# An attention and expert kernel: the norm's bias put in by ScalarE's copy, and the last block's routed rows made ahead of choosing

## The chip, the cores and the metric

The kernel runs on one core of one Trainium2 chip. The metric is the device time of one execution in microseconds, and the figure for a kernel is the median of its runs. Numbers of the engines come from one profiled execution.

## What is computed

2048 tokens of 128 numbers go through two layers, each added onto its input behind a layer norm. What the change touches is the norm with weight and bias ahead of the query and key projections, and the routed experts' input rows.

```python
x_norm = (x - mu) / jnp.sqrt(var + LN_EPS) * ln_w + ln_b
q = _l2norm(split_heads(x_norm @ Wq))      # 16 heads of 8
k = _l2norm(split_heads(x_norm @ Wk))
v = split_heads(x @ Wv)                     # no weight, no bias
align = jnp.einsum('bhtd,bhsd->bhts', q, k)
resonance = jax.nn.sigmoid((align - THRESH) * SHARP)
collapse = jnp.einsum('bhts,bhsd->bhtd', resonance * gate_q * gate_k, v)
...
x = x + _layernorm(attention)
xn = layernorm(layernorm(x)) * ln_gamma + ln_beta
probs = softmax(xn @ router_w)              # 8 experts, the best 2 for each token
out = sum of comb[:, e] * swiglu(xn, expert e) + swiglu(xn, shared expert)
x = x + _layernorm(out)
```

## The kernel before

Everything is written for the five engines by hand; each engine has its own list of instructions, in the order of the code, and semaphores join them. There is no scheduler.

**Tiles and stages.** Tokens go in four blocks of 512 (`NB` = 4, `TB` = 512, four parts of 128). The setup makes queries, keys and gated values of all blocks. Then come 4 x 64 attention rounds (`ROUNDS`): in one round TensorE makes the scores of four heads (L875), ScalarE takes the sigmoid (L759), and TensorE multiplies by the values (L889). The experts' work of block i-1 in the code's numbering is spread over the rounds of the block behind it; the last block's experts run alone, behind the last round.

**The setup** is ordered by the list `PROLOGUE`, which ScalarE and TensorE both walk. For a block, "tokens" is `turn_hidden` on TensorE (four transposes of `tok` into the PSUM bank `UB`, L820) and `transposed` on ScalarE (one copy of 128x512 from `UB` to `hT`, L697). "project" is `project_qkv` on TensorE: for each of four parts of 128 tokens a pair of fp32 matmuls for the bias (L835: `lnb_all`, the bias repeated for 128 tokens, against `w_qkv`), a pair for the tokens against the weights scaled by the norm's weight (L836: `hT` against `w_scaled`), both into the same 272 columns, and a pair for the values (L837: `hT` against the plain weights, 128 columns). Parts alternate between the PSUM banks `GB` and `OB`, so the third part waits until ScalarE has copied the first (`raw_ready`, L706). ScalarE then squares queries and keys ("square"), DVE makes them units (`unit`), ScalarE makes their high halves ("high", L715), DVE the low ones, GpSimd repeats them (L627), and TensorE turns them ("turn", L855). In blocks 2 and 3 the list puts an attention round and the high halves of the block before between "tokens" and "project", so ScalarE's queue holds two sigmoids and two high copies ahead of the first raw copy. DVE builds `lnb_all` (L1185) and `w_scaled` (L1204) once.

**The end of the last block's attention** is one chain on DVE: `attention_out` (both norms, ending in L1306, which writes `tok`), `expert_in` (scales and shifts the turned tokens, L1315, once TensorE has transposed them), `choose` (takes the two best experts from TensorE's router product, up to `mask`, L1359), `rows_scaled` (the rows to be routed, L1327 and L1328, from `tok` alone), `places` (where each row goes, from TensorE's ranking; slots at L1377, tile numbers at L1381), `rows_split` (high and low halves of the rows, L1333 and L1335). GpSimd's eight scatters (L640) wait for slots and rows; SP loads three tiles' weights as soon as the tile numbers are there, then waits for the scatters, reads the tiles back (L536), and loads the other weights. TensorE works off the two units left over from the block before and the shared expert, then waits for the tiles (L958).

Of the kernel before, what the change touches and what calls it, by code (L numbers as in the profile page):

```python
# [21 lines left out]
P = 128  # L22
T = 2048
D = 128
H = 16
# [4 lines left out]
TB = 512  # L30
SUB = TB // P
NB = T // TB
# [4 lines left out]
NQKV = 3 * D + H  # L37
# [17 lines left out]
ALU = mybir.AluOpType  # L55
# [65 lines left out]
def build(nc, x, wqkv, vecs, consts, ident16, wo, router, gu, down, out):  # L121
    ctx = ExitStack()
    with ctx:
# [3 lines left out]
        def sem(name):  # L127
            return ctx.enter_context(nc.semaphore(name))
# [91 lines left out]
        with ExitStack() as pro_ctx:  # L220
            def scratch(name, shape, dt=F32):
                return pro_ctx.enter_context(nc.sbuf_tensor(name, shape, dt))

            x_sb = scratch("x_sb", [P, ST, D])
            w_qkv = scratch("w_qkv", [P, NQKV])
            w_scaled = scratch("w_scaled", [P, 2 * D + H])
            lnb_all = scratch("lnb_all", [P, P])
            ssq = scratch("ssq", [P, NQK])
            rn = scratch("rn", [P, NQK])
            rn_t = scratch("rn_t", [P, NQK])  # L230
            gk_prod = scratch("gk_prod", [P, H, HD])
            gk_s = scratch("gk_s", [P, SUB * H])
            pwork = scratch("pwork", [P, 12 * TB])
        hT = pwork[:, 0:TB]

        raw = [m.rearrange("p (s n) -> p s n", s=SUB)
# [24 lines left out]
        def col(n):  # L261
            return vec_sb[:, n:n + 1]
# [37 lines left out]
        h_ready = sem("h_ready")  # L300
        hT_mm = sem("hT_mm")
        hT_ready = sem("hT_ready")
        qkv_mm = sem("qkv_mm")
        raw_ready = sem("raw_ready")
        sq_ready = sem("sq_ready")
# [163 lines left out]
        def wait(eng, s, value):  # L469

            if not isinstance(value, int) or value > 0:
                eng.wait_ge(s, value)
# [213 lines left out]
        def _(act):  # L686
# [6 lines left out]
            def transposed(b):  # L693
                act.wait_ge(hT_mm, b + 1)

                wait(act, qkv_mm, b * SUB)
                nc.scalar.activation(hT, UB, ACT.Copy).then_inc(hT_ready, 1)  # L697

            def project(b):
# [108 lines left out]
        def _(pe):  # L808
# [13 lines left out]

            def project_qkv(b, turned):

                pe.wait_ge(hT_ready, b + 1)
                if b == 0:

                    pe.wait_ge(setup, 4)

                wait(pe, qk_copied, 4 * turned)  # L830
                for j in range(SUB):

                    wait(pe, raw_ready, max(b * SUB + j - 1, 0))
                    bank, h, n = (GB, OB)[j % 2], hT[:, j * P:(j + 1) * P], 2 * D + H
                    nc.tensor.matmul(bank[:, 0:n], lnb_all[:], w_qkv[:, 0:n], start=True, stop=False)  # L835
                    nc.tensor.matmul(bank[:, 0:n], h, w_scaled[:], start=False, stop=True)  # L836
                    nc.tensor.matmul(bank[:, n:NQKV], h, w_qkv[:, n:NQKV], start=True, stop=True).then_inc(qkv_mm, 1)  # L837

            def turn_qk(b, projected, tokens):

# [52 lines left out]
            def gate_rows(i, g, readers):  # L893

                free(readers)
                if i == 0 and g == 0:

                    pe.wait_ge(setup, 7)
                nc.tensor.matmul(GB[:], gm_a[:], qT[:, g, :], start=True, stop=False)  # L899
                nc.tensor.matmul(GB[:], gm_b[:], qT[:, g, :], start=False, stop=True).then_inc(gateb_mm, 1)  # L900

# [240 lines left out]
        def _(dve):  # L1142
# [34 lines left out]
            def norms(j0, j1):  # L1177

                stats(link, lambda j: x_sb[:, j0 + j, :], j0, j1 - j0)
                for n in (0, 1):  # L1180
                    variance(link, var12[:, n, j0:j1], j0, j1, n)
                rsqrt(link, var12[:, :, j0:j1], fac12[:, :, j0:j1], fac_t[:, :, j0:j1])
                if j0 == 0:
                    dve.wait_ge(in_const, 3 * 16)
                    v.tensor_copy(lnb_all[:], col(V_LNB).to_broadcast([P, P])).then_inc(setup, 1)  # L1185

                link(v.tensor_tensor(fac2[:, j0:j1], fac12[:, 1, j0:j1], var12[:, 1, j0:j1], ALU.mult))
                link(v.tensor_tensor(fac2[:, j0:j1], fac2[:, j0:j1], fac12[:, 0, j0:j1], ALU.mult))
# [9 lines left out]
            def set_up():  # L1198

                dve.wait_ge(in_qkv, 16)  # L1200
                gk = vec_sb[:, V_GK:V_GK + HD].unsqueeze(1).to_broadcast([P, H, HD])
                link(v.tensor_tensor(gk_prod[:], w_qkv[:, D:2 * D].rearrange("p (h d) -> p h d", d=HD), gk, ALU.mult))
                link(v.tensor_reduce(w_qkv[:, 2 * D:2 * D + H], gk_prod[:], AX_X, ALU.add))
                v.tensor_scalar(w_scaled[:], w_qkv[:, 0:2 * D + H], col(V_LNW), None, ALU.mult).then_inc(setup, 1)  # L1204

            def gate_weights():

                v.tensor_copy(gq16[:, 0:1], col(V_GQ)).then_inc(setup, 1)
                dve.wait_ge(setup, 5)
                link(v.tensor_tensor(gq_parts[:, 0:1], col(V_GQ), gq16[:, 0:1], ALU.subtract))  # L1210
                link(v.tensor_copy(gq16[:, 1:2], gq_parts[:, 0:1]))
                link(v.tensor_tensor(gq_parts[:, 1:2], gq_parts[:, 0:1], gq16[:, 1:2], ALU.subtract))
                link(v.tensor_copy(gq16[:, 2:3], gq_parts[:, 1:2]))
                link(v.tensor_copy(gq_parts[:, 2:5], gq16[:, 0:3]))
                link(v.tensor_scalar(gm_t[:], const_sb[:, C_MA:C_MA + P], gq_parts[:, 2:3], None, ALU.mult))
                v.scalar_tensor_tensor(out=gm_a[:], in0=const_sb[:, C_MB:C_MB + P], scalar=gq_parts[:, 3:4], in1=gm_t[:],
                                       op0=ALU.mult, op1=ALU.add).then_inc(setup, 1)
                v.tensor_scalar(gm_b[:], const_sb[:, C_MA:C_MA + P], gq_parts[:, 4:5], None, ALU.mult).then_inc(setup, 1)
# [56 lines left out]
            def attention_out(i, link):  # L1275

                dve.wait_ge(proj_mm, i)
                sums = []
                for j in range(SUB + 1):

                    if j < SUB:
                        link.count(v.tensor_tensor(tok[:, j, :], GB[:, j * D:(j + 1) * D], vec_sb[:, V_BO:V_BO + D], ALU.add))
                        sums.append(link.n)
                    if j > 0:
                        link.after(sums[j - 1])
                        link.count(v.bn_stats(bst[:, j - 1, :], tok[:, j - 1, :]))
                link.after(link.n)
                dve.memset(pause[:], 0.0).then_inc(proj_read, 1)
                aggregate(link)
                variance(link, s_var, 0, SUB, False)  # L1290
                rsqrt(link, s_var, s_fac, s_t)
                for j in range(SUB):
                    ins = v.tensor_scalar(tok[:, j, :], tok[:, j, :], mv[:, j, 0:1], s_fac[:, j:j + 1], ALU.subtract, ALU.mult)
                    if j < SUB - 1:
                        link.count(ins)
                    else:
                        link(ins)
                dve.wait_ge(in_x1, i * 16)
                link(v.tensor_tensor(x1[i % 2], tok[:], x1[i % 2], ALU.add))
                stats(link, lambda j: x1[i % 2][:, j, :])  # L1300
                if i > 1:
                    unit_part(i - 1, *CARRIED_PARTS[0])
                variance(link, s_var, 0, SUB, True)
                rsqrt(link, s_var, s_fac, s_t)
                for j in range(SUB):
                    ins = v.tensor_scalar(tok[:, j, :], x1[i % 2][:, j, :], mv[:, j, 0:1], s_fac[:, j:j + 1], ALU.subtract, ALU.mult)  # L1306
                    if j < SUB - 1:
                        link.count(ins)
                    else:
                        ins.then_inc(n2_ready, 1)  # L1310

            def expert_in(i):

                dve.wait_ge(n2_mm, i)
                v.tensor_scalar(xnT, GB[:], scale(S_GAM), scale(S_BET), ALU.mult, ALU.add).then_inc(xn_ready, 1)  # L1315
# [8 lines left out]
            def rows_scaled(i, link):  # L1324

                rows = [grow[:, n, :].unsqueeze(1).to_broadcast([P, SUB, D]) for n in (0, 1)]
                link(v.tensor_tensor(xa, tok[:], rows[0], ALU.mult))  # L1327
                link(v.tensor_tensor(xa, xa, rows[1], ALU.add))  # L1328
# [277 lines left out]
                rounds(i, True)  # L1606
            collapse(NB - 1, NG - 1)
            attention_out(NB, link)
            expert_in(NB)
            choose(NB, link)  # L1610
            rows_scaled(NB, link)
            places(NB, link)
            rows_split(NB)
            for u, part in CARRIED_PARTS[1:-LAG]:
                unit_part(NB - 1, u, part)
                if u == NU - 2 and part == 0:
# [72 lines left out]
```

## Time and profile before

| | us |
|---|---|
| median of three runs | 707.93 |
| the three runs | 705.41, 707.93, 708.19 |
| the profiled execution | 705.83 |
| its span, first to last instruction | 703.6 |
| TensorE busy | 610.5 (87%) |
| ScalarE busy | 566.1 (80%) |
| DVE busy | 408.3 (58%) |
| GpSimd busy | 138.8 (20%) |

The profile is of one execution. Busy shares are averages over stages with different limits: in the rounds TensorE and ScalarE are both nearly always busy, in the first 80 us and behind 596 us neither is. An engine's name with "ld" is TensorE's weight load; a pair "x2" of fp32 matmuls is one product in the code. Idle time ahead of an instruction stands in brackets with what ended it.

### The profile page before, as it was taken

Reading aid. Unit: us, or ns where it says so; the run is one execution under the profiler, and the core shown is the slowest. Engines: PE = TensorE matmul, PEld = TensorE weight load, DVE = VectorE, ACT = ScalarE, POOL = GpSimd, SP = SyncE. Lnnn points to the kernel's source line nnn. Section 1 sums busy time; section 2 is a strip of 40 time slices with the busy share of each in tenths; the row PEclk is TensorE's granted clock in tenths of the full one; section 3 lists DMA queues with packets and bytes.
Section 4 is the critical chain, followed back from the end, with each engine's and each line's share of the span. In section 5 each row is a group of like instructions: output and inputs, shape, how many; then the busy total and the mean of one; then the engine's idle time right before and its main releaser. Section 6 shows DMA issues by size and latency. Waiting matters only on the chain.

```text
span 703.6 us, 15281 instructions
## 1 busy us (share of the span) xinstructions
PE 610.5 (87%) x5928; PEld 256.3 (36%) x5928; DVE 408.3 (58%) x1105; ACT 566.1 (80%) x664; POOL 138.8 (20%) x131
## 2 busy tenths in 40 slices
PE   3587999999999999999999999999999999256960
PEld 2453211112322344442333444423334444156850
DVE  6875284940452454537744656477446564785996
ACT  1578899999899999989989999899899998023630
POOL 1123000000013212200324322003243220030413
PEclk9889999999999999999999999999999999767995
DMA  8600001540015344430353445303544443047922
GB/s 321 251 31 31 31 9 20 232 150 1 8 53 177 116 121 133 142 98 11 99 151 134 135 131 143 112 11 99 143 135 122 136 135 116 0 152 254 391 74 56
DMA packets 47638, 82.02 MB, mean 117 GB/s; under 512 B 5456, under 2 KB 25168, under 8 KB 47568
## 3 DMA queue, kind: packets, MB, share of 16 engines
q1 hardware_dynamic: 45088, 76.31, 33.4%
q0 software_dynamic: 2048, 4.20, 2.1%
q8 instruction: 47, 0.77, 0.4%
q10 hardware_dynamic: 432, 0.54, 0.3%
q14 instruction: 23, 0.19, 0.1%
HBM read 64.59 MB, written 16.45 MB: 115 GB/s over the span
## 4 chain that ended last, share of the span: by engine, by line
PE 72%; DVE 10%; issue 6%; ACT 4%; POOL 3%; DMA 2%; SPq 0%; POOLq 0%; DVEq 0%
PE AV L889 37%; PE GB L963 14%; PE S L875 7%; PE UO L875 3%; PE GB L910 2%; ACT res L759 2%; DVE gate_q L1566 1%; DVE coll L1273 1%; POOL y_tok L654 1%; PE GB L958 1%; PE UO L855 1%; POOL xs_dram L640 1%; POOL res L654 1%; PE GB L835 1%; PE GB L899 1%
## 5 line engine op out<-in xcount | busy, mean ns | idle before, releaser
L759 ACT ACTIVATE res<-S 128x1024 f32<-128x1024 f32 x348 | 349.5, 1067 | 23.1 <-PE S L875 11.2
L889 PE MATMUL AV<-res,vg 128*8 128x512 f32 x2048 | 304.2, 595 | 1.8 <-DVE coll L1273 1.8
L759 ACT ACTIVATE res<-UO 128x1024 f32<-128x1024 f32 x164 | 175.4, 1070 | 8.3 <-PE S L875 6.7
L666 POOL TENSOR_TENSOR work<-work 128x512 f32<-128x512 f32 x46 | 58.4, 1270 | 266.2 <-DVE work L1407 265.9
L875 PE MATMUL S<-qT,kT 32*128 32x512 f16 x696 | 104.0, 387 | 2.7 <-ACT res L759 2.2
L1390 DVE TENSOR_SCALAR work<-GB,scl 128x512 f32<-128x512 f32 x55 | 44.5, 809 | 63.2 <-PE GB L963 62.3
L963 PE MATMUL GB<-xT,gu_ring 128*128 128x128 f16 x1044 | 74.0, 221 | 6.0 <-DVE gate_q L1566 2.3
L875 PEld LDWEIGHTS S<-qT,kT 32*128 32x128 f16 x696 | 25.8, 91 | 144.0 <-ACT res L759 91.8
L733 ACT ACTIVATE work<-work,scl 128x512 f32<-128x512 f32 x64 | 46.8, 732 | 28.7 <-DVE work L1390 28.7
L640 POOL DMA_INDIRECT xs_dram<-xrow,slot x32 | 32.3, 1008 | 188.7 <-issue 145.6
L963 PEld LDWEIGHTS GB<-xT,gu_ring 128*128 128x128 f16 x1044 | 59.1, 98 | 25.8 <-issue 17.4
L875 PE MATMUL UO<-qT,kT 32*128 32x512 f16 x328 | 63.6, 385 | 0.0
L889 PEld LDWEIGHTS AV<-res,vg 128*8 128x8 f32 x2048 | 36.7, 87 | 72.7 <-ACT res L759 30.4
L1407 DVE SCALAR_TENSOR_TENSOR work<-work,scl,GB 128x512 f32<-128x512 f32 x45 | 33.6, 746 | 27.5 <-PE GB L963 27.3
L1419 DVE TENSOR_TENSOR hid_lo<-work,hid_hi 128x512 f16<-128x512 f32 x64 | 44.1, 689 | 2.6 <-ACT hid_hi L749 1.0
L1566 DVE TENSOR_SCALAR gate_q<-GB 128x512 f32<-128x512 f32 x16 | 11.0, 689 | 51.2 <-PE GB L900 51.2
L875 PEld LDWEIGHTS UO<-qT,kT 32*128 32x128 f16 x328 | 15.4, 91 | 67.3 <-ACT res L759 45.6
L963 PE MATMUL GB<-dn_ring,hid_hi 128*128 128x128 f16 x320 | 31.4, 220 | 3.0 <-issue 1.6
L1273 DVE TENSOR_TENSOR coll<-AV,gate_q 128x512 f32<-128x512 f32 x16 | 11.0, 689 | 36.5 <-PE AV L889 36.5
L1427 DVE COPY xT<-GB 128x256 f16<-128x256 f16 x45 | 12.8, 290 | 32.9 <-PE GB L958 30.1
L963 PE MATMUL GB<-dn_ring,hid_lo 128*128 128x128 f16 x160 | 28.9, 219 | 0.0
L654 POOL DMA_INDIRECT y_tok<-ys_dram,slot x24 | 23.2, 965 | 25.6 <-DMA ys_dram<-work 19.8
(258 smaller groups left out, 688.0 us busy)
## 6 DMA issues: line engine op xcount, KB each, us to landing
gu_ring<-gu_dram SPq DMA_DIRECT2D x48, 512.0 KB, 3.4
dn_ring<-dn_dram SPq DMA_DIRECT2D x52, 256.0 KB, 2.9
work<-in_gu SPq DMA_DIRECT2D x8, 512.0 KB, 10.6
gu_dram<-gu_ring SPq DMA_DIRECT2D x8, 512.0 KB, 2.7
kT<-gu_dram SPq DMA_DIRECT2D x8, 512.0 KB, 5.2
ys_dram<-work SPq DMA_DIRECT2D x45, 64.0 KB, 2.7
work<-in_down SPq DMA_DIRECT2D x8, 256.0 KB, 11.0
dn_dram<-dn_ring SPq DMA_DIRECT2D x8, 256.0 KB, 2.9
```

Source lines behind the costliest of these rows:

```text
L640: nc.gpsimd.indirect_dma_start(xs_dram, bass.IndirectOffsetOnAxis(ap=slot[:, i % 2, n:n + 1], axis=0), xrow[:, n % SUB, :], None).then_inc ...
L654: nc.gpsimd.indirect_dma_start((y_last if late(i) else y_tok)[:, n // SUB, n % SUB, :], None, ys_dram[i % 2], bass.IndirectOffsetOnAxis(ap ...
L666: nc.gpsimd.tensor_tensor(hid[u % 2], prod[u % 2], sg[u % 2], ALU.mult).then_inc(hid_ready, 1)
L733: nc.scalar.activation(sg[c % 2], gate_c[c % 2], ACT.Silu if silu_whole(i, c) else ACT.Sigmoid, scale=scale(S_SIG)).then_inc(sg_ready, 1)
L759: nc.scalar.activation(res[:, k % 2, 2 * half:2 * half + 2, :].rearrange("p h t -> p (h t)"), score_banks(i, k, half).rearrange("p h t -> ...
L875: mm = nc.tensor.matmul(banks[:, j % 2, :], kT[r, g, s * P:(s + 1) * P], qT[r, g, :], start=True, stop=True)
L889: mm = nc.tensor.matmul(AV[32 * j:32 * j + HD, :], vg[:, s, G * g + j, :], res[:, k % 2, j, :], start=s == 0, stop=s == ST - 1)
L963: mm = nc.tensor.matmul(bank, w, v, start=first and n == 0, stop=last and n == 2)
L1273: v.tensor_tensor(coll[:, g, :], AV[:], gate_q[:], ALU.mult).then_inc(coll_ready, 1)
L1390: v.tensor_scalar(gate_c[u % 2], gate_bank(i, u), scale(S_HI), scale(S_LO), ALU.min, ALU.max).then_inc(gate_clipped, 1)
L1407: v.scalar_tensor_tensor(out=prod[u % 2], in0=gate_c[u % 2], scalar=scale(S_PROD), in1=up_bank(i, u), op0=ALU.mult, op1=ALU.mult).then_inc ...
L1419: v.tensor_tensor(hid_lo[:, n % LAG], hid[u % 2], hid_hi[:, n % LAG], ALU.subtract).then_inc(hid_split, 1)
```

## The change

In the setup, the norm's weight and bias no longer go through the weights. ScalarE copies the turned tokens twice: first to a new tile `normT`, with the norm's weight as scale and its bias as bias (both read from `vec_sb`), then to `hT` as before. TensorE multiplies `normT` by the plain weights for queries and keys and `hT` for the values; the four pairs of bias matmuls of each block are gone, and so are `lnb_all`, `w_scaled` and the two DVE operations that made them. TensorE starts a block's projection on `normT_ready` and waits for `hT_ready` only ahead of the first values product.

Behind the last round, `rows_scaled` stands ahead of `expert_in`, and `rows_split` ahead of `choose`; the other three blocks keep their order.

```diff
-                nc.scalar.activation(hT, UB, ACT.Copy).then_inc(hT_ready, 1)
+                nc.scalar.activation(normT[:], UB, ACT.Identity, scale=col(V_LNW), bias=col(V_LNB)).then_inc(normT_ready, 1)
+                nc.scalar.activation(hT, UB, ACT.Copy).then_inc(hT_ready, 1)
...
-                pe.wait_ge(hT_ready, b + 1)
+                pe.wait_ge(normT_ready, b + 1)
...
-                    nc.tensor.matmul(bank[:, 0:n], lnb_all[:], w_qkv[:, 0:n], start=True, stop=False)
-                    nc.tensor.matmul(bank[:, 0:n], h, w_scaled[:], start=False, stop=True)
-                    nc.tensor.matmul(bank[:, n:NQKV], h, w_qkv[:, n:NQKV], start=True, stop=True).then_inc(qkv_mm, 1)
+                    nc.tensor.matmul(bank[:, 0:n], normT[:, r], w_qkv[:, 0:n], start=True, stop=True)
+                    if j == 0:
+                        pe.wait_ge(hT_ready, b + 1)
+                    nc.tensor.matmul(bank[:, n:NQKV], hT[:, r], w_qkv[:, n:NQKV], start=True, stop=True).then_inc(qkv_mm, 1)
...
-                    v.tensor_copy(lnb_all[:], col(V_LNB).to_broadcast([P, P])).then_inc(setup, 1)
...
-                v.tensor_scalar(w_scaled[:], w_qkv[:, 0:2 * D + H], col(V_LNW), None, ALU.mult).then_inc(setup, 1)
...
             attention_out(NB, link)
+            dve.wait_ge(n2_ready, NB)
+            rows_scaled(NB, link)
             expert_in(NB)
+            rows_split(NB)
             choose(NB, link)
-            rows_scaled(NB, link)
             places(NB, link)
-            rows_split(NB)
```

TensorE's queue at the start of the setup, before: the turning of block 0 (`UO`, from `tok`) and the first two parts of its projection, into `GB` and `UO`.

```order
L820 MATMUL UO<-const_sb,tok 128x128 x4
L835 MATMUL GB<-w_qkv,lnb_all 128x272
L836 MATMUL GB<-w_scaled,pwork 128x272
L837 MATMUL GB<-w_qkv,pwork 128x128
L835 MATMUL UO<-w_qkv,lnb_all 128x272
L836 MATMUL UO<-w_scaled,pwork 128x272
L837 MATMUL UO<-w_qkv,pwork 128x128
```

The same place now (`pwork` is where `hT` lies).

```order
L821 MATMUL UO<-const_sb,tok 128x128 x4
L836 MATMUL GB<-w_qkv,normT 128x272
L839 MATMUL GB<-w_qkv,pwork 128x128
L836 MATMUL UO<-w_qkv,normT 128x272
L839 MATMUL UO<-w_qkv,pwork 128x128
```

Two products a part are left of three. ScalarE's queue in block 2, before: the copy of the turned tokens, the two sigmoids of the first round, the high halves of block 1, and the first raw copies.

```order
L697 ACTIVATE pwork<-UO 128x512
L759 ACTIVATE res<-S 128x1024 x2
L715 ACTIVATE pwork<-coll 128x64x8 x2
L706 ACTIVATE pwork<-GB 128x400
L706 ACTIVATE pwork<-UO 128x400
```

The same place now.

```order
L697 ACTIVATE normT<-UO,vec_sb 128x512
L698 ACTIVATE pwork<-UO 128x512
L760 ACTIVATE res<-S 128x1024 x2
L716 ACTIVATE pwork<-coll 128x64x8 x2
L707 ACTIVATE pwork<-GB 128x400
L707 ACTIVATE pwork<-UO 128x400
```

One copy more stands ahead of the sigmoids. DVE's queue behind the last norm, before: the tokens, `expert_in`, and from the mask on the two row operations (`work` holds the rows, `grow` the scales).

```order
L1306 TENSOR_SCALAR tok<-work,mv,small 128x128 x4
L1315 TENSOR_SCALAR work<-GB,scl 128x512
L1340 COPY logit<-GB 128x32
...
L1359 TENSOR_TENSOR mask<-hot 128x32
L1327 TENSOR_TENSOR work<-tok,grow 128x512
L1328 TENSOR_TENSOR work<-work,grow 128x512
L1366 TENSOR_TENSOR full<-GB,const_sb 128x32
...
L1381 TENSOR_SCALAR tile_e<-tilef 128x15
L1333 CAST xrow<-work 128x4x128
L1335 TENSOR_TENSOR xrow<-work,xrow 128x4x128
```

The same place now.

```order
L1306 TENSOR_SCALAR tok<-work,mv,small 128x128 x4
L1327 TENSOR_TENSOR work<-tok,grow 128x512
L1328 TENSOR_TENSOR work<-work,grow 128x512
L1315 TENSOR_SCALAR work<-GB,scl 128x512
L1333 CAST xrow<-work 128x4x128
L1335 TENSOR_TENSOR xrow<-work,xrow 128x4x128
L1340 COPY logit<-GB 128x32
...
L1359 TENSOR_TENSOR mask<-hot 128x32
L1366 TENSOR_TENSOR full<-GB,const_sb 128x32
```

The four row operations now stand around `expert_in`, and nothing is left between the mask and `places`, nor behind it.

## Rows read from the trace of the kernel before

**Rows 1.** The page's chain that ended last, shares of the span by line.

```profile
PE AV L889 37%; PE GB L963 14%; PE S L875 7%; PE UO L875 3%; PE GB L910 2%; ACT res L759 2%; DVE gate_q L1566 1%; DVE coll L1273 1%; POOL y_tok L654 1%; PE GB L958 1%; PE UO L855 1%; POOL xs_dram L640 1%; POOL res L654 1%; PE GB L835 1%; PE GB L899 1%
```

**Rows 2.** The chain by pieces, block 0's projection: start, length in us, what.

```profile
12.57 1.27 PE GB L835 x2
13.85 0.91 PE GB L836 x2
...
15.18 0.70 PE UO L835 x2
...
16.56 0.46 PE GB L835 x2
...
18.88 0.51 ACT pwork L706
```

**Rows 3.** The same chain, DVE ahead of block 0's tokens.

```profile
9.01 0.23 DVE lnb_all L1185
```

**Rows 4.** Groups by line: ScalarE copies of 128x512; busy us, mean ns | idle before.

```profile
L733 ACT ACTIVATE work<-work,scl 128x512 f32<-128x512 f32 x64 | 46.8, 732 | 28.7 <-DVE work L1390 28.7
...
L749 ACT ACTIVATE hid_hi<-work 128x512 f16<-128x512 f32 x18 | 11.1, 619 | 0.4 <-DVE work L1400 0.4
...
L697 ACT ACTIVATE pwork<-UO 128x512 f32<-128x512 f32 x4 | 2.4, 593 | 10.3 <-PE UO L820 10.3
```

**Rows 5.** Timeline, ScalarE, high halves of block 0: start, us, engine line op.

```profile
26.35 1.15 ACT L715 ACTIVATE pwork<-pwork 128x512 f16<-128x512 f32 x2
```

**Rows 6.** Timeline, ScalarE in block 2.

```profile
36.52 0.60 ACT L697 ACTIVATE pwork<-UO 128x512 f32<-128x512 f32 x1 [1.22 <-PE UO L820]
37.06 1.94 ACT L759 ACTIVATE res<-S 128x1024 f32<-128x1024 f32 x2
38.88 1.15 ACT L715 ACTIVATE pwork<-coll 128x512 f16<-128x512 f32 x2
...
43.13 0.50 ACT L706 ACTIVATE pwork<-UO 128x400 f32<-128x400 f32 x1 [0.64 <-PE UO L837]
```

**Rows 7.** Timeline, TensorE behind stops in the setup.

```profile
21.01 0.72 PE L835 MATMUL GB<-w_qkv,lnb_all 128*128 128x272 f32 x2 [1.53 <-ACT pwork L697]
...
53.05 0.73 PE L835 MATMUL GB<-w_qkv,lnb_all 128*128 128x272 f32 x2 [0.17 <-ACT coll L706]
...
59.96 1.93 PE L855 MATMUL UO<-id,pwork 128*128 128x128 f16 x16 [2.07 <-ACT y_tok L725]
```

**Rows 8.** Windows of 1 us: busy PE, PEld, DVE, ACT, POOL, granted clock, DMA share, GB/s.

```profile
60.00:61.00 1.00, 1.00 (x10) 0.86 (x11) 0.86 (x5) 0.73 (x1) 0.00 (x0) 0.50 0.00 0
...
632.00:633.00 1.00, 0.00 (x0) 0.00 (x0) 0.31 (x2) 0.91 (x2) 0.76 (x1) 1.00 1.04 404
```

**Rows 9.** Timeline behind the last round, all engines.

```profile
611.89 1.12 DVE L1306 TENSOR_SCALAR tok<-work,mv,small 128x128 f32<-128x128 f32 x4
...
614.28 0.81 DVE L1315 TENSOR_SCALAR work<-GB,scl 128x512 f32<-128x512 f32 x1 [1.27 <-PE GB L924]
...
619.21 0.68 DVE L1327 TENSOR_TENSOR work<-tok,grow 128x512 f32<-128x512 f32 x1
...
619.71 0.25 PE L948 MATMUL GB<-mask,id 128*128 128x8 f16 x4
...
620.66 0.19 DVE L1366 TENSOR_TENSOR full<-GB,const_sb 128x32 f32<-128x32 f32 x1
...
622.55 0.17 DVE L1377 CAST slot<-slotf 128x8 uint32<-128x8 f32 x1
...
623.79 0.69 DVE L1335 TENSOR_TENSOR xrow<-work,xrow 128x512 f16<-128x512 f32 x1
...
625.25 1.18 POOL L640 DMA_INDIRECT xs_dram<-xrow,slot  x1 [15.01 <-DVE xrow L1335]
...
638.88 0.61 PE L958 MATMUL S<-id,work 128*128 128x128 f16 x4 [7.44 <-DMA work<-xs_dram]
```

**Rows 10.** The chain by pieces, landing of the last scatter.

```profile
634.33 2.23 DMA xs_dram<-xrow,slot
```

More of the change, by code:

```diff
@@ L225, in build @@
             w_qkv = scratch("w_qkv", [P, NQKV])
-            w_scaled = scratch("w_scaled", [P, 2 * D + H])
-            lnb_all = scratch("lnb_all", [P, P])
             ssq = scratch("ssq", [P, NQK])
@@ L233, in build @@
             pwork = scratch("pwork", [P, 12 * TB])
+            normT = scratch("normT", [P, TB])
         hT = pwork[:, 0:TB]
@@ L302, in build @@
         hT_ready = sem("hT_ready")
+        normT_ready = sem("normT_ready")
         qkv_mm = sem("qkv_mm")
@@ L823, in project_qkv @@
             def project_qkv(b, turned):
-                pe.wait_ge(hT_ready, b + 1)
+                pe.wait_ge(normT_ready, b + 1)
                 if b == 0:
-                    pe.wait_ge(setup, 4)
+                    pe.wait_ge(setup, 3)
                 wait(pe, qk_copied, 4 * turned)
@@ L833, in project_qkv @@
                     wait(pe, raw_ready, max(b * SUB + j - 1, 0))
-                    bank, h, n = (GB, OB)[j % 2], hT[:, j * P:(j + 1) * P], 2 * D + H
-                    nc.tensor.matmul(bank[:, 0:n], lnb_all[:], w_qkv[:, 0:n], start=True, stop=False)
-                    nc.tensor.matmul(bank[:, 0:n], h, w_scaled[:], start=False, stop=True)
-                    nc.tensor.matmul(bank[:, n:NQKV], h, w_qkv[:, n:NQKV], start=True, stop=True).then_inc(qkv_mm, 1)
+                    bank, r, n = (GB, OB)[j % 2], slice(j * P, (j + 1) * P), 2 * D + H
+                    nc.tensor.matmul(bank[:, 0:n], normT[:, r], w_qkv[:, 0:n], start=True, stop=True)
+                    if j == 0:
+                        pe.wait_ge(hT_ready, b + 1)
+                    nc.tensor.matmul(bank[:, n:NQKV], hT[:, r], w_qkv[:, n:NQKV], start=True, stop=True).then_inc(qkv_mm, 1)
             def turn_qk(b, projected, tokens):
@@ L896, in gate_rows @@
                 if i == 0 and g == 0:
-                    pe.wait_ge(setup, 7)
+                    pe.wait_ge(setup, 6)
                 nc.tensor.matmul(GB[:], gm_a[:], qT[:, g, :], start=True, stop=False)
@@ L1202, in set_up @@
                 link(v.tensor_tensor(gk_prod[:], w_qkv[:, D:2 * D].rearrange("p (h d) -> p h d", d=HD), gk, ALU.mult))
-                link(v.tensor_reduce(w_qkv[:, 2 * D:2 * D + H], gk_prod[:], AX_X, ALU.add))
-                v.tensor_scalar(w_scaled[:], w_qkv[:, 0:2 * D + H], col(V_LNW), None, ALU.mult).then_inc(setup, 1)
+                v.tensor_reduce(w_qkv[:, 2 * D:2 * D + H], gk_prod[:], AX_X, ALU.add).then_inc(setup, 1)
             def gate_weights():
                 v.tensor_copy(gq16[:, 0:1], col(V_GQ)).then_inc(setup, 1)
-                dve.wait_ge(setup, 5)
+                dve.wait_ge(setup, 4)
                 link(v.tensor_tensor(gq_parts[:, 0:1], col(V_GQ), gq16[:, 0:1], ALU.subtract))
```

## The prediction

> **What bounds the kernel now.** I read the page's chain by line first, then the chain piece by piece, the timeline of both ends of the span, and the windows for the granted clock. The chain by line [rows 1] is TensorE through almost all of the span: the AV matmuls of the 256 attention rounds alone are 37%. The change touches neither a round nor an expert unit; it touches the setup ahead of the rounds (0 to 80 us) and the end of the last block's attention (613 to 625 us). So only two questions count: how much earlier the rounds start, and how much earlier the last block's rows are in DRAM. Between 80 and 600 us the chain stays on TensorE with short DVE pieces, so I let an earlier start pass through unchanged.
>
> In the setup each block of 512 tokens goes one way: TensorE turns it, ScalarE copies it out of PSUM (L697), TensorE projects it, ScalarE copies four raw results, squares them, and DVE makes units. In block 0 the chain runs down the projecting matmuls themselves [rows 2]. At the end, DVE is the chain from 596 us on, then GpSimd's eight scatters, and TensorE stands still 7.44 us for the tiles [rows 9]. That stop hides everything TensorE does between 622 and 632 us, so what DVE hands to GpSimd earlier is worth its full time there.
>
> **Setup, what goes.** Four pairs of L835 in each of four blocks. In block 0 the chain gives the removed work as 0.91 (the second pair at the low clock, since the first matmul's 0.36 of latency stays with whichever comes first), 0.70, 0.46 and again 0.46 [rows 2]: 2.53 us. A part comes back: the clock rises in this trace while the second pair of L835 runs (0.70 is one matmul at each level), after 2.6 us of unbroken matmuls, and that will not come sooner because there are fewer of them. So about 0.46 us of what is left moves to the low clock, and I count -2.1. The copy L1185 on DVE held the chain for at most 0.23 us [rows 3]; what stands behind it overlaps its end, so -0.1. The scaling of the weights (L1204) was followed by the statistics of the other blocks, off the chain.
>
> **Setup, what comes.** One more ScalarE copy a block, and TensorE now waits for the new one, with a scale and a bias read from SBUF. The plain copy takes 0.593. The nearest row for operands read per partition is L733, 0.732 against 0.619 for the plain L749 of the same size [rows 4]: 0.11 for one such operand. Ends: 0.60 if they cost nothing, 0.82 for two at 0.11; I take 0.77, so +0.17 where TensorE waits. [...]
>
> The second copy (hT) runs beside the first matmul pair, which takes 1.27 us with its latency at the low clock and 0.72 at the full one [rows 2, 7]; hT is needed only behind it, 0.6 us later. It is hidden. If it were not, each block would lose at most 0.6.
>
> Block 0: -2.1 - 0.1 + 0.17 = -2.0.
>
> Block 1: its projection is not what the next step waits for. high(0) starts at 26.35 [rows 5], when DVE's units of block 0 and the last raw copy of block 1 are both just done. Afterwards the projection of block 1 loses another 4 x 0.46 and ends some 0.8 us before the units. So nothing more is gained: 0.
>
> Block 2: here ScalarE is late next. Counted in the times of before: the new copy from 36.52 to 37.29, hT to 37.80, two sigmoids to 39.65 (they started at 37.06), high(1) 1.15 to 40.75, the first raw copy to 41.16 [rows 6]. The third part of the projection writes the bank which that copy reads, so TensorE now stops there, and starts at 41.21: 0.95 with latency and 0.68 for the last two parts, last copy from 42.86. Before it was 43.13 [rows 6]: only -0.27 of the 1.8 us that the matmuls lose.
>
> Block 3 has the same order, and there TensorE waited for the first raw copy already (0.17 us, ahead of 53.05 [rows 7]). ScalarE's work ahead of that copy grows by 0.60 for hT and 0.17 for the new copy, with a step of 0.02; behind it two pairs of 0.46 go: 0.79 - 0.92 = -0.13.
>
> From there the setup is ScalarE's, in the same order as before. Setup: -2.0 - 0.3 - 0.1 = -2.4. Ends: -2.9 if the new copy costs what the old one did, -1.1 by the first rival.
>
> **The last block.** Two DVE operations of 0.69 (L1327, L1328) move ahead of L1315, and two (L1333, 0.42; L1335, 0.69) ahead of choosing [rows 9]. (a) Tokens are done at 613.02. Two operations of 0.70 with a step of 0.03 end at 614.48, L1315 started at 614.28 when TensorE had turned: it is 0.22 late, and all behind it. (b) The splitting falls into the 1.9 us in which TensorE routes: free; without that cover it would cost 1.1. (c) Between the mask and L1366, L1327 and L1328 go. They ended at 620.63, TensorE's ranking at 619.96, so L1366 can start at 620.00 instead of 620.66: -0.66, with (a) -0.44. (d) GpSimd waited for L1335, done at 624.48, and issued 0.77 later. Now the last thing is L1377, done at 622.72 - 0.44 = 622.28: -2.20. SP's queue is moved by (c) alone: its three weight loads wait for the tile numbers.
>
> (e) The scatters now run under those weight loads. Before, the last one was issued at 634.33, with the weights already in, and landed in 2.23 [rows 10]; until 633 the DMA moved 404 GB/s [rows 8]. The last is now issued at 632.13, while weights flow to about 633.0. Bounds: nothing, or 0.9 if its rows wait for the end of that stream. I take +0.3, since only the last tenth of the scatters' time lies there. Last block: -2.2 + 0.3 = -1.9; ends -1.3 and -2.2. Behind it everything (tiles, weights from the fourth on, units, gather) hangs on the landing and moves with it.
>
> **Sum:** -2.4 - 1.9 = -4.3 us. The profiled execution took 705.83 (span 703.6), so its like would take 701.5. That execution is near the low end of the timed ones (705.41, 707.93, 708.19). The middle of the four is 706.9, and I predict 706.9 - 4.3 = 702.6.
>
> **Rivals.**
> [...]
> 2. The scatters wait for the weight stream: last block -0.44 - 0.9 (the moved tile numbers, and what the emptier DMA gives back), total -2.4 - 1.3 = -3.7, so 703.2. For: 404 GB/s. Against: the scatters are issued one each 1.26 us and were already under that stream before.
> 3. The setup's gain is absorbed before the rounds are over, by something that does not move (weights from HBM, SP's saves). Then only -1.9 is left, 705.0. Against: no such wait in the chain.
> [...]
> 5. That the change does not do what it says: the order of instructions shows both parts in place, so this is left without a chance.
>
> **Numbers.** Forecast 58%; rival 1 20%, rival 2 10%, rival 3 8%, rival 4 4%. About 0.5% (3.5 us) is what a measurement here can tell from no change. Faster by more than that: nearly all of the forecast (55), a part of rivals 1 and 2 (12): 0.67; within: 0.30; slower: 0.03. Range: from the forecast with both terms at their best end (-5.1) on a fast execution down to 700.2, up to rival 3 with a slow one, 705.9.
>
> **What would show it.** Setup: the last raw copy of block 0 at about 16.8 instead of 18.88, high(0) near 24.4, the last raw copy of block 3 2.4 us earlier than it was, and TensorE waiting for a raw copy in the middle of blocks 2 and 3. The new copy's mean between 0.60 and 0.82. Granted clock 1.00 at 50 to 54 us. Last block: L1315 0.2 late against L1306, GpSimd's first scatter 10.0 us behind the end of L1306 (12.2 before), the landing of the last scatter at most 0.5 longer. The prediction is wrong if the rounds start less than 1.5 us earlier or the tiles' turning less than 1.3 us earlier than the setup alone explains.

## The result and the profile after

The changed kernel's median is 703.17 us in six executions (701.72 to 705.43), the kernel before beside it 707.02. The ratio is 0.9949, with a 95% interval of 0.9934 to 0.9964: 3.6 us faster (2.5 to 4.7). The forecast was 702.6. The profiled execution took 703.3, its span 701.1 against 703.6.

The forecast lies within the interval, yet this one profile does not divide it as the prediction did. The two parts can be measured apart, from the same instruction in each trace. L1306, the last block's final norm, started at 611.62, against 611.89 in [rows 9]: all the setup gave in this execution is 0.27 us, where 2.4 were forecast. From the start of L1306 to the end of the span it was 89.5 us, against 91.7: 2.2 us, where 1.9 were forecast.

First ScalarE's copies, by the groups of lines (busy us, mean ns of one, idle before). They answer to [rows 4].

```profile
L734 ACT ACTIVATE work<-work,scl 128x512 f32<-128x512 f32 x64 | 46.9, 732 | 27.4 <-DVE work L1390 27.4
...
L697 ACT ACTIVATE normT<-UO,vec_sb 128x512 f32<-128x512 f32 x4 | 3.1, 774 | 10.3 <-PE UO L821 10.3
L698 ACT ACTIVATE pwork<-UO 128x512 f32<-128x512 f32 x4 | 2.3, 587 | 0.0
```

The copy with scale and bias takes 0.774, as forecast (0.77).

Then the chain through block 0's projection (start, length in us, what), which answers to [rows 2].

```profile
14.46 0.91 PE UO L836 x2
15.37 0.43 PE UO L839 x2
15.79 0.91 PE GB L836 x2
16.70 0.43 PE GB L839 x2
17.13 0.54 PE UO L836 x2
17.66 0.23 PE UO L839 x2
17.90 0.02 issue
17.92 0.51 ACT pwork L707
```

A pair of 272 columns takes 0.91 at the low clock and 0.46 at the high one: in block 1 the steps from one instruction to the next show both, 0.91 from 21.43 us at a granted 0.50 and 0.46 from 24.05 at 1.00. In this stretch the level is read off these lengths alone, because the column of the granted clock has 1.00 from 8 to 20 us in every profile here, low pairs or not. One window of 1 us out of it (the clock is the third column from the right):

```profile
16.00:17.00 1.00, 1.00 (x5) 0.84 (x4) 0.86 (x5) 0.33 (x1) 0.00 (x0) 1.00 1.06 408
```

So what the clock does in block 0 does not show in an execution's mean granted clock either. The third part of the projection still ran low, where in the profile of before [rows 2] the second saw the rise. So the last raw copy is at 17.92 instead of the 16.8 that was expected, 1.0 earlier than before and not 2.1.

Blocks 2 and 3 in TensorE's timeline (start, length, line, operation, what ended the idle time before).

```profile
36.38 1.28 PE L836 MATMUL GB<-w_qkv,normT 128*128 128x272 f32 x2 [0.32 <-ACT normT L697]
37.87 1.11 PE L836 MATMUL UO<-w_qkv,normT 128*128 128x272 f32 x2
40.12 1.27 PE L836 MATMUL GB<-w_qkv,normT 128*128 128x272 f32 x2 [0.70 <-ACT pwork L707]
41.61 1.11 PE L836 MATMUL UO<-w_qkv,normT 128*128 128x272 f32 x2
...
53.84 0.73 PE L836 MATMUL GB<-w_qkv,normT 128*128 128x272 f32 x2 [1.75 <-ACT coll L707]
```

The stops in the middle are where the prediction put them, each ended by a raw copy: 0.70 in block 2, and 1.75 in block 3, where it had been 0.17 [rows 7]. But block 2 ran at the low clock to its end, with a granted 0.50 in every window from 28 to 44 us. Three windows of 1 us:

```profile
22.00:23.00 1.00, 1.00 (x5) 0.88 (x4) 0.90 (x4) 0.18 (x1) 0.00 (x0) 0.50 1.05 406
...
41.00:42.00 1.00, 1.00 (x4) 0.83 (x4) 1.00 (x3) 0.14 (x1) 1.00 (x3) 0.50 0.00 0
...
64.00:65.00 1.00, 0.78 (x8) 0.22 (x10) 0.97 (x3) 1.00 (x2) 0.00 (x0) 0.50 0.00 0
```

In the profile of before the same three windows have a granted 1.00. From the new copy's start to the start of the last raw copy, block 2 took 7.64 us; before it took 6.61 [rows 6].

```profile
35.55 0.78 ACT L697 ACTIVATE normT<-UO,vec_sb 128x512 f32<-128x512 f32 x1 [1.22 <-PE UO L821]
...
43.19 0.50 ACT L707 ACTIVATE pwork<-UO 128x400 f32<-128x400 f32 x1 [0.83 <-PE UO L839]
```

That took back what block 0 had gained: the new copy of block 2 was 0.97 earlier than the old one, the last raw copy 0.06 later.

Last, the end, timeline of all engines, answering to [rows 9].

```profile
611.62 1.11 DVE L1306 TENSOR_SCALAR tok<-work,mv,small 128x128 f32<-128x128 f32 x4
...
614.22 0.81 DVE L1315 TENSOR_SCALAR work<-GB,scl 128x512 f32<-128x512 f32 x1
...
615.09 1.88 PE L933 MATMUL GB<-rws,work 128*128 128x8 f32 x8 [1.12 <-DVE work L1315]
615.40 0.69 DVE L1335 TENSOR_TENSOR xrow<-work,xrow 128x512 f16<-128x512 f32 x1
...
619.93 0.19 DVE L1366 TENSOR_TENSOR full<-GB,const_sb 128x32 f32<-128x32 f32 x1 [0.70 <-PE GB L950]
621.83 0.17 DVE L1377 CAST slot<-slotf 128x8 uint32<-128x8 f32 x1
622.28 1.02 POOL L640 DMA_INDIRECT xs_dram<-xrow,slot  x1 [12.31 <-DVE slot L1377]
...
623.61 1.22 POOL L640 DMA_INDIRECT xs_dram<-xrow,slot  x1 [0.30 <-issue]
...
636.62 0.61 PE L960 MATMUL S<-id,work 128*128 128x128 f16 x4 [6.73 <-DMA work<-xs_dram]
```

Against L1306's start, L1315 is 0.21 late (2.60 instead of 2.39), L1366 0.46 early (8.31 instead of 8.77), GpSimd's first scatter 2.70 early (10.66 instead of 13.36). The landing of the last scatter, in the chain by pieces, answers to [rows 10]:

```profile
631.48 2.94 DMA xs_dram<-xrow,slot
```

It takes 0.71 longer than before, and the tiles' turning is 1.99 early on the same clock (25.00 us behind L1306's start instead of 26.99).

### The profile page after: what moved, and what is told of

Same layout as the page of the kernel before. It is cut to its first block, busy times and chain, and to the rows that moved or that the text cites. A ratio compares the mean times of both kernels' runs of the same rounds, so it can differ in the third digit from the quotient of the medians.

```text
span 701.1 us, 15219 instructions
## 1 busy us (share of the span) xinstructions
PE 608.6 (87%) x5896; PEld 252.7 (36%) x5896; DVE 408.1 (58%) x1103; ACT 568.6 (81%) x668; POOL 138.4 (20%) x131
## 4 chain that ended last, share of the span: by engine, by line
PE 73%; DVE 9%; issue 7%; ACT 4%; POOL 3%; DMA 3%; SPq 0%; POOLq 0%; DVEq 0%
PE AV L891 38%; PE GB L965 15%; PE S L877 7%; PE UO L877 3%; PE GB L912 2%; ACT res L760 2%; DVE gate_q L1566 1%; DVE coll L1273 1%; POOL y_tok L654 1%; POOL xs_dram L640 1%; PE GB L960 1%; PE GB L836 1%; POOL res L654 1%; DMA ys_dram<-work 1%; PE UO L857 1%
```

## The experiments

**The parts alone.** The first kernel undoes the end's part:

```diff
             attention_out(NB, link)
-            dve.wait_ge(n2_ready, NB)
-            rows_scaled(NB, link)
             expert_in(NB)
-            rows_split(NB)
             choose(NB, link)
+            rows_scaled(NB, link)
             places(NB, link)
+            rows_split(NB)
```

> The setup's part of the change alone; the end keeps the order of before. [...] Theory C (clock: the matmuls are gone, and what is left of them runs slower in some executions): the gain differs between executions, 0 to 2.4 us, median near -1.5, and goes with the granted clock of the setup. Theory S (ScalarE's added copy eats the gain whatever the clock): always about -0.2 us, whatever the clock. Rival to both, that the setup gives its full -2.4 and the profiled execution was an odd one: -2.4 us in nearly all executions.

Measured: 705.19 against 707.25, ratio 0.9974 (0.9962 to 0.9986): -1.8 us (-1.0 to -2.7). That rules out "always -0.2". The full 2.4 lies within the interval, but the twelve executions divide by their mean granted clock. Six have 0.941 to 0.950 and average 706.1; six have 0.953 to 0.955 and average 705.0. Against the 707.3 that the kernel before averages beside them, the second six gain 2.3, close to the full 2.4, and the first six 1.2. The kernel before has 0.953 to 0.958 in every one of the executions beside these experiments.

The second puts the end's part into the kernel before (the same lines the other way round).

> The end's part alone; the setup is that of before. In the profile of the changed kernel SP read the tiles 2.14 us earlier and the turning of block 3 was only 0.28 us earlier, so the end's own share is -1.9 there. Theory: -1.9 us (-1.6 to -2.3), the last scatter landing about 0.7 us later than the 2.23 us of before because it is issued under the weight stream. Rival (scatters wait for the weight stream to end): -1.3 or less. Rival (the emptier DMA and an earlier gather give more than is moved): -2.5 or more.

Measured: 705.36 against 707.25, ratio 0.9972 (0.9960 to 0.9984): -2.0 us (-1.1 to -2.8), the forecast's term. The last scatter lands in 2.38 here, 0.15 more than before, where 0.7 was expected.

Its profile shows something else. Its setup is that of before, instruction by instruction, but in the chain block 0 goes like this:

```profile
15.36 0.91 PE UO L835 x2
16.27 0.91 PE UO L836 x2
17.18 0.43 PE UO L837 x2
17.60 0.91 PE GB L835 x2
18.51 0.57 PE GB L836 x2
19.08 0.22 PE GB L837 x2
...
20.48 0.51 ACT pwork L706
```

By these lengths the clock rose in the third part (0.91, then 0.57), not in the second as in [rows 2] (0.70), and the last raw copy comes 1.6 us later, from the same code. Block 2 took 7.54 here and 6.61 in the profile of before, so block 2 could run longer in the setup of before as well. L1306 starts at 614.06, 2.2 us later than in the profile of before. So the moment of the rise is not tied to the kernel's work alone, and two single profiles can't be compared in the setup to better than about 2 us.

**The copy by itself.** Each product with `normT` is made twice:

```diff
                     nc.tensor.matmul(bank[:, 0:n], normT[:, r], w_qkv[:, 0:n], start=True, stop=True)
+                    nc.tensor.matmul(bank[:, 0:n], normT[:, r], w_qkv[:, 0:n], start=True, stop=True)
```

> The setup's part with the saved work put back: each product of normT and the query and key weights is made twice, so TensorE has as many matmuls as before, and only ScalarE's second copy is added. The output is unchanged. It prices the added copy by itself. By the sum: block 0 +0.2, block 1 about +0.2, block 2 and 3 up to +0.79 each, the ScalarE work ahead of the first raw copy: +1.5 to +2.0 us against the kernel before. If the copy lies beside other work (its cover holds everywhere): +0.3 at most. The difference to the setup's part alone is then what the removed matmuls are worth: 2.5 to 4 us if they are on the chain, under 1 us if ScalarE bounds the setup.

Measured: 707.76 against 707.25, ratio 1.0010 (0.9997 to 1.0022): +0.7 us (-0.2 to +1.6). The expected 1.5 to 2.0 is mostly missed; the copy costs less than a plain count of it. The difference to the setup's part alone is 2.5 us, at the lower end of what was expected if the removed matmuls are on the chain. This run also says what brings the executions with a lower clock. It has the added copies and TensorE's full work, and its twelve executions have mean clocks of 0.953 to 0.960, none lower. The setup's part alone has the same copies and less work, and six of its twelve lie at 0.950 or below. So it is the removed matmuls, and not the added copies, that bring them.

**The copy to hT.**

```diff
-                nc.scalar.activation(normT[:], UB, ACT.Identity, ...).then_inc(normT_ready, 1)
-                nc.scalar.activation(hT, UB, ACT.Copy).then_inc(hT_ready, 1)
+                nc.scalar.activation(normT[:], UB, ACT.Identity, ...).then_inc(hT_ready, 1)
...
-                    nc.tensor.matmul(bank[:, n:NQKV], hT[:, r], w_qkv[:, n:NQKV], ...)
+                    nc.tensor.matmul(bank[:, n:NQKV], normT[:, r], w_qkv[:, n:NQKV], ...)
```

> The changed kernel without ScalarE's second copy: the values are projected from normT too, so they carry the norm's weight and bias, which the reference's values don't; the rest is the same. It prices the copy to hT. The prediction's walk has it in front of the first raw copy in blocks 2 and 3 and hidden in 0 and 1: blocks 2 and 3 then each end up to 0.6 us earlier: -0.8 to -1.2 against the changed kernel. If ScalarE's queue has room there: 0 to -0.3.

Measured: 701.66, beside 702.75 for the changed kernel (next experiment) and 706.42 for before: 1.1 us less by the medians, 1.9 by the ratios (0.9922, 0.9897 to 0.9947, against 0.9949, 0.9929 to 0.9969). The intervals overlap, so by the times alone the size is open. The traces agree with the walk: from the new copy to the first raw copy it is 3.53 us in block 2 and 3.64 in block 3 here, 4.00 in both with the second copy. ScalarE's queue has no room for it there.

**The changed kernel once more.** No edit.

> The changed kernel itself once more, beside the others of this comparison. The setup's part alone measured -0.26% and the end's part alone -0.28%. If the two are independent: -0.54%, 703.4. If the profile of the changed kernel (setup worth only 0.2 us) was typical: -2.1 us, 705.1.

Measured: 702.75 against 706.42, ratio 0.9949 (0.9929 to 0.9969), -3.6 us (-2.2 to -5.0). The parts alone, -1.8 and -2.0, add up to it within their intervals. Of the thirteen executions of the changed kernel, seven have a mean clock of 0.943 to 0.949 and average 704.0, six have 0.953 to 0.957 and average 702.3. This profile (0.957) is one of the second kind: block 2 takes 6.24 us from the new copy to the last raw copy (36.08 to 42.32), 0.37 less than in the profile of before. 0.27 was forecast. Block 2 alone does not make the kind, though: in the profile of the setup's part alone it took 7.65, at a mean clock of 0.953.

**The stops filled.** Products that nobody reads go where TensorE waits:

```diff
+                wait(pe, raw_ready, max(b * SUB - 1, 0))
+                for _ in range(3):
+                    nc.tensor.matmul(GB[:, 0:D], ident, ident, start=True, stop=True)
                 pe.wait_ge(normT_ready, b + 1)
...
+                    if j == 2 and b >= 2:
+                        for _ in range(2):
+                            nc.tensor.matmul(UB[:, 0:2 * D], normT[:, 0:P], w_qkv[:, 0:2 * D], start=True, stop=True)
                     wait(pe, raw_ready, max(b * SUB + j - 1, 0))
```

> The changed kernel with products that nobody reads: three of 128 columns while TensorE waits for normT in each block, two of 256 columns where it waits for the first raw copy in blocks 2 and 3. Theory C: the clock rises sooner or falls less often; against the changed kernel -0.5 to -1.5 us and a higher granted clock between 16 and 45 us. Theory S: no gain, 0 to +0.3 us, since ScalarE is late whatever TensorE does.

Measured: 702.24 against 707.25; ratio 0.9947 (0.9927 to 0.9967), the same as the changed kernel's, so on the average the expected 0.5 to 1.5 is not shown. The eleven executions lie 5.9 us apart, further than those of any kernel above: four with a clock of 0.945 or 0.946 take 705.9 to 706.3, seven with 0.955 to 0.958 take 700.4 to 704.1. The fill does not stop the bad case from happening, and the two cases differ by about 4 us.

More fill: ahead of block 0's turning, in the stop for the last block's norms, and in the one for the tiles.

```diff
+            def idle_work(bank, count):
+                for _ in range(count):
+                    nc.tensor.matmul(bank[:, 0:3 * P], id16[:, 0:P], id16[:], start=True, stop=True)
...
+                if b == 0:
+                    idle_work(UB, 19)
...
             unit_part(NB - 1, *CARRIED_PARTS[0], [])
+            idle_work(S[:, 3, :], 60)
             pe.wait_ge(proj_read, NB)
...
+                if u == 0:
+                    idle_work(S[:, 3, :], 28)
                 turn_tiles(NB, u, [])
```

> The kernel with filled stops (702.24, -5.0 us), with more products nobody reads: 19 of 384 columns ahead of block 0's turned queries, 60 where TensorE waits for the last block's norms, 28 where it waits for the first tile. [...] If the fill runs over its stop, slower.

Measured: 699.74 against 706.42, ratio 0.9901 (0.9879 to 0.9924), 7.0 us faster than before. The author's estimate for full speed behind all these stops was 2.5 to 4 us less than the filled kernel's 702.24, about 699. From 28 to 44 us the granted clock is 1.00, where the profiles of the changed kernel without this fill had 0.50 for most of it. The tiles' turning ran high too (granted 1.00 from 633 us, 0.40 us instead of 0.61). The routing did not gain: the last tokens' turning ran high (granted 1.00 at 610 us) and the routing behind the next stop low (0.50 from 612 us).

```profile
610.18 0.63 PE L938 MATMUL GB<-const_sb,tok 128*128 128x128 f32 x4 [1.91 <-DVE tok L1321]
612.39 1.87 PE L945 MATMUL GB<-rws,work 128*128 128x8 f32 x8 [1.58 <-DVE work L1330]
```

The same kernel again:

> The most filled kernel again, beside the others of this comparison: -6.7 us against the kernel before (-0.99%) as the last time. The sum of its parts would be: the filled projections -1, the norms' stop -1.5, the tiles' stop and block 0's turning the rest.

699.76 against 706.88, ratio 0.9917 (0.9884 to 0.9949), seven executions from 696.6 to 705.7. In its profile the low stretch ahead of block 2 is back in part, at 0.50 from 33 to 36 us. It is the fastest version here, by its medians twice, but also the one with the widest spread.

**Which fill it is.** The first has only the 60 products, the second only the 28.

> The changed kernel with 60 products of 384 columns, which nobody reads, in the stop in which DVE does the last block's norms, and no other fill. [...]

> The changed kernel with 28 such products where TensorE waits for the first tiles, and no other fill. [...] Rival: the weights (three tiles early, the rest behind the tiles) bound the first units: 0 to -0.5.

Measured: 702.51 and 702.94 against 706.88, ratios 0.9939 (0.9925 to 0.9953) and 0.9942 (0.9928 to 0.9955). Against the changed kernel's 0.9949 that is nothing that can be told. The author had estimated 1.3 to 1.7 us for the first, with its turning (1.09) and routing (1.88) at full speed, and 1 to 2 for the second, with the first units behind the tiles at full speed. Neither came. In the first the turning took 0.72 instead of 1.09, but the routing 1.87 as before, at a granted 0.50 from 613 us, and it reached the scatters no sooner. In the second the tiles' turning was still 0.61, at a granted 0.50 from 636 us. Neither stop explains the most filled kernel's gain alone; what is left is the setup (19 products and the small ones together) or all of them at once. That was not tried apart. Its two profiles put a part on each side of the last norm: the norm (L1306, here L1321) starts at 608.92 and 609.84, against 611.62 and 610.75 in the changed kernel's two, and from there to the end it is 87.9 and 87.6 us, against 89.5 and 89.3.

**The kernel before with the same fill** (without the products in the middle of blocks 2 and 3):

> The kernel before with the fill of the most filled kernel, except the two products in the middle of blocks 2 and 3, for which it has no stop. The difference to the most filled kernel is what the change is worth with TensorE's clock high in setup and end. By the prediction's terms without clock: block 0 four pairs of 0.46, less 0.1, plus 0.17; blocks 2 and 3 -0.4; end -1.9: -4.1 us. If the change's worth does not depend on the clock: the measured -3.6.

Measured: 704.62 against 706.88, ratio 0.9968 (0.9953 to 0.9984). The most filled kernel beside it is 4.9 us less by the medians, 3.6 by the ratios. Both answers that were set against each other (4.1 and 3.6) lie within that; it stays open whether the change is worth more with the clock high.

**The weight stream and the scatters.**

```diff
-                    for t in range(3):
-                        load_weights(i, t)
+                    load_weights(i, 0)
                     for n in range(3):
                         load_tiles(i, n)
+                    for t in (1, 2):
+                        load_weights(i, t)
```

> The changed kernel, but SP issues the weights of one tile ahead of the reading back of the tiles instead of three; the other two follow behind it. It asks whether the weight stream delays the last scatter. The changed kernel's last scatter landed in 2.94 us, 2.23 before. If the stream is the cause: 2.2 here, the tiles read back 0.7 us earlier. The weights of tiles 1 and 2 then come late, so the time may still be worse: -0.7 to +2 us. If the stream is not the cause: 2.9 again.

The chain by pieces of this kernel, at the last scatter:

```profile
630.62 2.23 DMA xs_dram<-xrow,slot
...
632.86 2.27 DMA work<-xs_dram
```

2.23, as before the change, where the changed kernel's two profiles had 2.94 and 2.59. That is what was expected if the stream of weights delays the landing, by 0.4 to 0.7 us there. It is the profile of one execution. The others fit, but with a wide spread: all four with the end's order of before have 2.23; of the nine with the new order and three weight loads ahead one has 2.23 too (the filled stops), the others 2.38 to 3.74, with a mean of 2.71 for the nine. The time did not gain: 703.09, ratio 0.9950 (0.9934 to 0.9966). From the start of L1306 to the end of the span it took 89.9 us, the changed kernel 89.5 and 89.3: what the tiles gained, the later weights took back.

## Why the prediction was nearly right, and where it was not

**The sum:** -4.3 was forecast, -3.6 measured in both comparisons. The changed kernel is faster, at the edge of what counted as more than no change (0.51%). By one of the prediction's own signs it missed: it called itself wrong if the rounds start less than 1.5 us earlier, and the last raw copy of block 3 came 0.12 earlier in the first profile (55.51 against 55.63) and 1.05 in the second. That sign asked of single profiles what they can't tell, since the setup of before itself had this copy at 55.63 and at 57.75.

**The end, -1.9:** measured -2.0 alone. (a) L1315 late by 0.22: 0.21. (b) The splitting is free under the routing: L1335 ended at 616.1, the routing at 617.0. (c) -0.44: -0.46. (d) -2.20 was too small. GpSimd's first scatter came 2.70 earlier, because it now starts 0.28 behind the end of the DVE instruction that it waits for, not 0.77 as it did behind L1335; the profiles of the parts alone have the same two figures. Why the latency differs was not tried. (e) +0.3 was too small as well: the last landing took 0.4 to 0.7 more in the changed kernel's profiles, and from the first scatter to the last it was 9.20 instead of 9.08. The two misses nearly cancel: that -1.9 came out is in part luck.

**The setup, -2.4:** measured -1.8 (-1.0 to -2.7); -2.3 in the executions with the higher mean clock and -1.2 in the others. The new copy's price (+0.17 where TensorE waits) was right in each of four copies. Blocks 2 and 3 were right where the clock was as before: block 2 -0.37 for -0.27, and block 3 took 6.24 us instead of 6.49 from the copy to the last raw copy, -0.25 for -0.13. The hidden copy to hT is on ScalarE's path in blocks 2 and 3, as the walk had it.

The step that failed is block 0's -2.1: "the clock rises in this trace while the second pair of L835 runs ... and that will not come sooner". It was taken as a fixed moment, and it is not one. From the first copy to the last raw copy block 0 took 6.96 and 8.38 us in the two profiles of the old setup, and 5.44, 5.99, 6.32 and three times 6.57 in the six of the new one without fill in it. The averages are 7.67 and 6.24, so -1.4 where the term with the new copy made -1.9, and each of them has a spread of about 0.7 to each side that the profile of one execution doesn't show.

**Rival 1,** the low clock behind TensorE's longer stops, had 20%. Its price was 1.3 us, the last half of block 3 at the low level, and the setup's end of -1.1 is the forecast with it (-2.4 + 1.3). No run shows that term: block 3's last half, behind the stop of 1.75 us, kept full speed in the profile (0.73 for the pair, a granted 1.00 from 53 to 56 us); what ran low was block 1 and block 2. And no run shows that the length of a stop decides it, which was the author's assumption. In block 1 the clock fell within the microsecond from 20 us on, behind a stop of 1.16 us (ahead of 20.23), shorter than the one of 1.53 that had left it at full speed [rows 7]. The stop of 2.07 ahead of 59.96 was followed by 0.50 from 60 us on [rows 7, 8]; the one of 2.07 in the changed kernel's profile, ahead of 59.84, by 1.00 in the windows of 59 and 60 us. Another profile of the kind with a lower mean clock (the kernel with one copy, 0.948) had block 1 at full speed and 0.50 from 27 to 40 us, so the place is not fixed either.

A loss by the clock is in part what happens all the same: the setup's change, and no other, brings executions with a mean clock of 0.941 to 0.950, about half of them, and these take 1.1 us (the setup's part alone) or 1.7 us (the changed kernel) longer than the others. That the two kinds of execution differ by the clock is shown by the runs, and that the removed matmuls bring the slower kind by the run that puts them back. Which stops decide it stays open: filling some of them did not keep the bad case away.

**Rival 2,** the scatters waiting for the stream, is in part what happens, by the experiment with one tile's weights first: the cause fits, the price on the landing was 0 to 1.5 us over the profiles, 0.5 on the average. **Rival 3,** a gain absorbed on the way, is out: the parts alone add up. **Rival 4,** a slower kernel by the low clock all through the setup (4%), did not happen: no execution of the changed kernel took as long as the median of before (at most 705.43 against 707.02, and 704.81 against 706.42), and the first profile had full speed again from 45 to 61 us.

## What to carry to other kernels

Here work taken from TensorE in a stretch with stops was partly paid back in clock: the setup's part gained 2.3 us in the executions with a mean clock of 0.953 to 0.955 and 1.2 in those with 0.941 to 0.950. So cost each removed matmul at both levels that the trace shows (0.91 and 0.46 for a pair), and look whether the executions are of two kinds. Where two changes sit in one kernel, measure each alone, by the times of many executions. Counting from one common instruction in each trace shows where the time went, but not how much: a single profile said 0.3 us for a part that is worth 1.8, and the stretch behind L1306 took 91.7, 92.5 and 90.7 us in three profiles with the same end. Operations that need only an earlier result belong where their engine waits for another one, and the gain is to be counted from when the next engine's last input is ready, not from their own length: the four operations take 2.48 us together, GpSimd's last input was ready 2.21 earlier against L1306, and its first scatter began 2.70 earlier.

## What was not expected of the hardware

The same setup code reached the last raw copy of block 0 at 18.88 in one profiled execution and at 20.48 in another, and the last norm 2.2 us apart. Of that, 0.2 was there at the first copy; the rest goes with the moments at which the clock rose or fell: in block 0 it rose in the second part and in the third, by the lengths, and the next granted 0.50 was from about 29 to 39 us and from about 32 to 42. GpSimd began its scatter 0.77 us behind one DVE instruction and 0.28 behind another. And the mean granted clock of a whole execution, which moves only between 0.943 and 0.957 for the changed kernel, tells the two kinds of execution apart, though it says nothing of block 0.
